# Output matmuls in groups of two, and inverse sums turned in half arrays, in a two-layer kernel

**Profile.** One profiled execution on the slowest core, in us unless ns is written; L12 is line 12 of the kernel. 1 busy time (PEld: TensorE's weight loads), 2 busy tenths in 40 slices (PEclk: granted clock), 3 DMA queues, 4 the chain that ended last, 5 costly groups with the idle time before them and its releaser, 6 DMA issues.

```text
span 245.8 us, 4498 instructions; the slowest of 8 cores (244.1 to 245.8 us)
## 1 busy us (share of the span) xinstructions
PE 224.0 (91%) x1674; PEld 146.4 (60%) x1674; DVE 189.1 (77%) x319; ACT 148.6 (60%) x334; POOL 110.9 (45%) x120
## 2 busy tenths in 40 slices
PE   7779999799999999999999877969999999997795
PEld 7457654546455464746567654757576675655585
DVE  2687775948676766868648799889979899589993
ACT  2758665666668494868571894966558485623420
POOL 6350661240601010101011759794987959776542
PEclk9889999999999999999999999997999999999999
DMA  6940022030110000000000000011031200253101
GB/s 162 327 166 0 3 89 85 1 88 0 54 34 3 0 0 4 1 3 0 3 0 4 0 0 0 3 44 43 0 107 24 85 0 4 37 183 96 30 0 43
DMA packets 5652, 10.61 MB, mean 43 GB/s; under 512 B 888, under 2 KB 1400, under 8 KB 5632
## 3 DMA queue, kind: packets, MB, share of 16 engines
q1 hardware_dynamic: 5632, 10.34, 14.3%
HBM read 9.27 MB, written 0.28 MB: 39 GB/s over the span
## 4 chain that ended last, share of the span: by engine, by line
PE 53%; DVE 25%; issue 9%; ACT 5%; DMA 5%; POOL 1%; SPq 0%; DVEq 0%; ACTq 0%; POOLq 0%
PE PS L408 9%; PE PS L973 7%; DVE NMAX L667 5%; PE PS L62 5%; PE PS L63 5%; PE PS L64 5%; PE PS L383 5%; PE PS L367 4%; PE PS L987 3%; DVE PT L673 3%; DVE HL L68 3%; DMA WRAW<-w_qkv 3%; DMA GT<-gate_scratch 2%; PE PS L394 2%; DVE QP L1216 2%
## 5 line engine op out<-in xcount | busy, mean ns | idle before, releaser
L564 ACT ACTIVATE PR<-PS,NMAX 128x512 f32<-128x512 f32 x64 | 43.4, 684 | 32.7 <-DVE NMAX L667 32.7
L334 POOL TENSOR_SCALAR RB<-RINV 128x512 f32<-128x512 f32 x8 | 4.9, 617 | 77.3 <-DVE RINV L681 77.3
L667 DVE TENSOR_REDUCE NMAX<-PS 128x2 f32<-128x1024 f32 x32 | 38.9, 1218 | 0.6 <-PE PS L367 0.2
L68 DVE TENSOR_TENSOR HL<-HB,HH 128x512 fp32r<-128x512 f32 x32 | 32.5, 1019 | 6.9 <-POOL HH L1406 6.6
L1151 ACT ACTIVATE HB<-PS,CONST 128x512 f32<-128x512 f32 x32 | 22.0, 692 | 19.3 <-PE PS L64 17.0
L1137 ACT ACTIVATE A<-PS 128x512 f32<-128x512 f32 (+3 forms) x64 | 24.6, 439 | 14.5 <-PE PS L973 14.5
L673 DVE COPY PT<-PS 128x512 f32<-128x512 f32 x32 | 21.9, 684 | 14.9 <-PE PS L383 14.9
L383 PEld LDWEIGHTS PS<-ident,PR 64*128 64x128 f32 x512 | 18.6, 139 | 20.8 <-issue 19.5
L367 PE MATMUL PS<-QK 64*128 64x512 f32 x192 | 30.2, 418 | 0.0
L408 PE MATMUL PS<-PT,V 128*64 128x512 f32 x112 | 29.8, 615 | 0.3 <-DVE X L756 0.3
L1433 POOL TENSOR_TENSOR A<-A,causal 128x512 f32<-128x512 f32 x16 | 25.0, 1564 | 7.8 <-ACT A L1137 7.8
(11 more groups left out here) (224 smaller groups left out, 482.9 us busy)
## 6 DMA issues: line engine op xcount, KB each, us to landing
W1R<-w SPq DMA_DIRECT2D x8, 256.0 KB, 2.7
W2R<-w SPq DMA_DIRECT2D x8, 256.0 KB, 3.0
GT<-gate_scratch SPq DMA_DIRECT2D x8, 256.0 KB, 4.0
WRAW<-w_qkv SPq DMA_DIRECT2D x3, 512.0 KB, 6.5
QP<-QT SPq DMA_DIRECT2D x12, 64.0 KB, 2.0
WO<-w_o SPq DMA_DIRECT2D x1, 512.0 KB, 8.8
X<-x SPq DMA_DIRECT2D x1, 256.0 KB, 3.4
RAW<-w_qk SPq DMA_DIRECT2D x1, 256.0 KB, 9.2
```

The costliest lines, as they stand in the source:

```text
L68: return nc.vector.tensor_tensor(lo, src, hi.bitcast(F32), ALU.subtract)
L564: last = nc.scalar.activation(PR[:, c % 2, s, :], PS[:, 2 * (c % 2) + s, :], ACT.Exp, bias=NMAX[:, c % 2, s:s + 1], accum_out=RSUM[:, c // ...
L667: nc.vector.tensor_reduce(NMAX[:, c % 2, :], PS[:, b:b + 2, :], AX.X, ALU.max, negate=True).then_inc(max_ready, 1)
```

**Starting point.**

| what | value |
|---|---|
| median of 3 timed runs | 249.62 us |
| lowest of them | 248.57 us |
| the profiled execution's own time | 247.62 us |
| its span, slowest core (all cores) | 245.8 us (244.1 to 245.8) |
| PE, TensorE matmul, busy | 224.0 us, 91% |
| DVE, VectorE | 189.1 us, 77% |
| ACT, ScalarE | 148.6 us, 60% |
| POOL, GpSimd | 110.9 us, 45% |
| granted TensorE clock, by core | 0.979 to 0.993 |
| chain of work that ended last | PE 53%, DVE 25%, issue 9%, ACT 5% |

**Reference program.**

```python
xn = layernorm(x)
q = einsum('bsm,hmd->bhsd', xn, kernel[0])      # likewise k, v
attn = softmax(einsum('bhsd,bhtd->bhst', q, k) / (64 * 64 * 16))
out = einsum('bhst,bhtd->bhsd', attn, v)        # then one product with WO
x = x + out @ WO + receptance_ffn(xn)           # layer 0
xn = layernorm(x)
x = x + linear_attention(xn) + expert_ffn(xn)   # layer 1
```

**Modification.** The output matmuls of a pair run as blocks 0 and 1 after the third scores and blocks 2 and 3 after the fourth, with the key projection between the groups. The inverse sums are turned in two 64-row halves, written to two banks, and copied from both by one ScalarE instruction; the waits ahead of them are changed to match.

```diff
--- before.py
+++ after.py
@@ -267,9 +267,9 @@
             q = i * P + r * DH
             return PT[n % 2][:, :, :, q:q + DH].rearrange("p s t q -> p (s t) q")
 
-        def inverse_bank(n):
-
-            return 4 if n + 1 < PAIRS else 1
+        def inverse_banks(n):
+
+            return slice(4, 6) if n + 1 < PAIRS else slice(1, 4, 2)
 
         def sync(sp):
             sp.dma_start(X[:], x).then_inc(x_in, 16)
@@ -388,10 +388,14 @@
                 pe.wait_ge(rb_ready, n + 1)
                 if n + 1 < PAIRS:
                     pe.wait_ge(ta_copied, TILES * (n + 1))
+                    pe.wait_ge(tb_copied, TILES * (n + 1))
                 else:
-                    pe.wait_ge(exp_ready, UNITS - 1)
+                    pe.wait_ge(exp_ready, UNITS)
+                banks = PS[:, inverse_banks(n), 0:TILES * DH]
                 for t in range(TILES):
-                    last = nc.tensor.transpose(PS[:, inverse_bank(n), cols(t)], RB[:, t, :, :].rearrange("p s d -> p (s d)"), ident[:])
+                    for r, rows in enumerate(HALVES):
+                        last = nc.tensor.transpose(banks[:, r, t * DH:(t + 1) * DH], RB[rows, t, :, :].rearrange("p s d -> p (s d)"),
+                                                   ident[rows, rows])
                 last.then_inc(r_ready, 1)
 
             def outputs(n, t):
@@ -500,16 +504,16 @@
                     for f in range(2 * FB):
                         last = nc.tensor.matmul(PS[:, 7, cols(f)], RAW1[:, f, :], centre[:], start=True, stop=True)
                     last.then_inc(qk1_ready, 1)
-                outputs(n - 1, 0)
                 turn(c)
                 scores(n, 2)
+                outputs(n - 1, 0)
                 outputs(n - 1, 1)
                 if n + 2 < PAIRS:
                     pe.wait_ge(q_split, n + 3)
                     project((WKH, WKL), n + 2, 7, k_ready)
-                outputs(n - 1, 2)
                 turn(c + 1)
                 scores(n, 3)
+                outputs(n - 1, 2)
                 outputs(n - 1, 3)
                 turn(c + 2)
             def last_outputs(half, bank):
@@ -576,7 +580,9 @@
                 act.wait_ge(r_ready, n + 1)
                 if n:
                     act.wait_ge(o_scaled, n)
-                nc.scalar.activation(RT[:], PS[:, inverse_bank(n), :], ACT.Copy).then_inc(r_copied, 1)
+                nc.scalar.activation(RT[:].rearrange("p (t r q) -> p r t q", r=2, q=DH),
+                                     PS[:, inverse_banks(n), 0:TILES * DH].rearrange("p r (t q) -> p r t q", q=DH),
+                                     ACT.Copy).then_inc(r_copied, 1)
 
             act.wait_ge(cleared, 1)
             nc.scalar.activation(WARM[:], WARM[:], ACT.Sqrt)
```

**Effect.** Slower: a run takes 1.6% more time than it did.

The changed kernel took 253.59 us in the median of 4 runs (252.57 to 253.93), the kernel before 249.64 us beside it (median of 4). The ratio is 1.0164 with a 95% interval of 1.0102 to 1.0225: slower by about 1.6%, by more than the measurement is uncertain, and outside the forecast range. Whether it is more than 2% stays open, as the interval reaches past that. One of the four runs of either kernel (253.59 and 257.53 us) was in a slower state and is left out of the ratio.

A forecast was written before the change was run, and what follows sets the result against it. The prediction took a ScalarE-VectorE loop, nearly as long as TensorE's queue, to bound the kernel: 0.47 us delay against 0.45 us slack, about zero per middle pair, last pair perhaps 0.5 less 0.2, giving 250.0 us, range 246.3 to 252.3.

The forecast's parts named there:

- Joined output blocks save 0.44 us in a middle pair: Layer 0's pair loop, TensorE: two adjacent output blocks take 1.94 us, separate ones 1.08 each; two joinings save 0.44 us.
- Halves save another 0.20 us of TensorE's time: Inverse sums in layer 0's pairs: four full transposes take 0.63 us, halves an estimated 0.43, so TensorE gains 0.20 us.
- The copy of the inverse comes 0.47 us later: ScalarE, middle pair: inverse sums also wait for ScalarE's copy, so the inverse's copy begins near 90.3 instead of 89.84 us.
- A slack of 0.45 us absorbs that, so a middle pair stays as it was: ScalarE-VectorE loop: 0.45 us between the key's high and low halves offsets the 0.47 us delay, about zero per middle pair.
- Seven like pairs: Layer 0's pair loop: about zero per middle pair; the slower case counts 0.68 us in each of seven pairs.
- The last pair costs perhaps 0.5 us, and the last inverse gives 0.2 back: Last pair: no query projection hides the 0.60 us inverse copy, costing perhaps 0.5 us; the last inverse returns 0.2.
- The named slower case: New wait not absorbed: 0.68 us in each of seven pairs, 0.6 more in the last, 255.0 us; over 2% slower: 0.07.

**Why the prediction was wrong.**

The main cause of the 1.6% is the bank that the second half of the inverse sums goes to. Turned in halves they go to banks 4 and 5, and bank 5 is emptied by ScalarE's copy of the turned scores, so TensorE waits 0.86 us for it where it waited 0.16 us for VectorE's copy of bank 4. With the second half sent to the free bank 6 instead, and nothing else changed from the second pair on, the wait was gone and the kernel took 0.9962 of the time before instead of 1.0164. So a second bank by itself cost nothing that can be measured; the late reader of bank 5 did. The halves alone, in the old order, made it 1.0216; the new order alone made it 0.9938.

The prediction said "no change", 250.0 us; it was 253.59 us. Point by point:

- *Joined output blocks save 0.44 us in a middle pair.* Near in size, partly by luck: the new order alone took 13.10 us for a middle pair against 13.50 us, 0.40 less. But from start to start the four output blocks fell from 4.05 to 3.73 us, so joining gave 0.32 us; the rest is a wait ahead of a turn that shrank by about 0.2 us, less some 0.14 us of idle time that came up ahead of the pair's first turn. The Trainium skill, "TensorEngine Tiling (Array Packing)", section "Key Properties", says that a change of the tiling mode drains TensorE. The trace is in line with that: two output blocks take 2 x 1.08 us apart and 1.94 us together.
- *Halves save another 0.20 us of TensorE's time.* Wrong. The records are shorter, 0.46 us (the prediction's own estimate was 0.43) against 0.63, but from the start of the inverse sums to the start of the projection behind them it is 0.39 us either way (before, 89.17 to 89.56; changed, 90.92 to 91.31). What counts here for TensorE's queue is start to start, not the length of a record. The projection's line before:

```profile
89.56 0.48 PE L62 MATMUL PS<-XH,WQL 128*128 128x512 f32 x1
```

- *The copy of the inverse comes 0.47 us later.* Right in kind and size: it started 1.23 us after the start of ScalarE's preceding copy, against 0.70 us, 0.53 later.
- *A slack of 0.45 us absorbs that, so a middle pair stays as it was.* This step failed in its reason, though the miss is small: a middle pair took 13.65 us, 0.15 more than before. The gap between the key's high half and its low half was set by TensorE's turn, which stands behind the inverse sums in TensorE's queue. In the old order it therefore moved back with them: with the halves alone the gap was 0.63 us and a middle pair took 0.73 us more than before. The faster order had used the gap up: with the order alone the middle pair is down to 13.10 us and the gap to 0.04 us. On top of that the delay went in whole (13.65 - 13.10 = 0.55 us). The prediction counted one slack against the delay and left TensorE's gain to be lost for free.
- *Seven like pairs.* This step failed most. The first inverse sums waited 1.38 us for ScalarE where they had waited for nothing, which put 1.25 us more between them and the product ahead of them; the stretch to the second was 0.26 us shorter, so 0.99 us of that was left. The pair without a key projection (sixth to seventh) has nothing of that slack: 13.04 us against 12.35 us, of which the order alone makes 0.14 us. The first inverse sums and the product ahead of them, before and then changed:

```profile
32.76 1.16 PE L487 MATMUL PS<-WRKV,KEY 128*128 128x128 f32 x8
34.05 0.65 PE L394 MATMUL PS<-ident,RB 128*128 128x128 f32 x4
```

```profile
33.06 1.16 PE L491 MATMUL PS<-WRKV,KEY 128*128 128x128 f32 x8
35.60 0.46 PE L397 MATMUL PS<-ident,RB 64*128 64x64 f32 x8 [1.38 <-ACT PT L576]
```

- *The last pair costs perhaps 0.5 us, and the last inverse gives 0.2 back.* The price of the missing cover was right: the order alone made the last pair 0.48 us longer (11.32 against 10.84 us), and on the one core whose clock held in the changed kernel it cost 11.08 - 10.84 = 0.24 us. What the step left out is the clock. On the other seven it fell, with a granted clock of 0.72 over 117 to 123 us on the slowest, and there the last pair cost 12.55 - 10.84 = 1.71 us. With an output block put back ahead of that one turn it took 10.36 us, and the kernel's ratio was 1.0094 instead of 1.0164, with overlapping intervals.

The sum on the slowest core: -0.26 + 4 x 0.15 + 0.69 + 1.71 = 2.74 us from the first inverse sums to the last, and 1.25 us ahead of the first, some 4.0 us. The medians differ by 3.95 us, but the spans of these two profiled cores differ by 6.0 us, so the agreement with the medians doesn't prove every term. Of the rest, 1.75 us lies behind layer 0, where the program is the same: from the warming transposes to the end it took 117.3 us on the slowest core of the profile after and 115.6 us before. That goes with the clock. Over all cores of the six profiles, a core that kept a granted clock of 1.00 in the first 60 us of that stretch took 113.7 to 114.4 us for it, and one with 0.91 to 0.97 took 114.9 to 117.3 us; before, two of eight cores kept it, after, none. Why it fell on more cores isn't shown.

The named slower case (0.68 us in every pair, 255.0 us) was the closer one in its number, by luck: in the changed kernel the wait cost a middle pair 0.15 us net, and the rest of the loss stood ahead of the first inverse sums, in the stretch without a key projection and in the last pair. It came true with the halves alone, where every middle pair took 0.73 us more.

**What to carry to other kernels.**

Before a result is spread over another buffer, ask who empties that buffer and how late: a wait added for a second reader sits on that reader's chain, and here it closed a circle (ScalarE's copy, TensorE's turn, ScalarE's next copy). A slack can be spent once: if one half of a change speeds up the engine that made the slack, it isn't there for the other half. Cost the first, the last and every odd turn of a loop by themselves, since cover that exists in the middle may be missing there.

**What the hardware showed that was not expected.**

In the profiled executions TensorE's clock fell where two of its waits lay close together, and not where one stood alone. With 0.89 us, a short burst and then 0.78 us idle, seven of eight cores lost clock in the changed kernel, and the pair took 12.5 to 12.7 us against 11.08 us on the core that kept its clock. On the slowest core the granted clock was 0.72 over 6 us, a mixture of the two levels of 1.2 and 2.4 GHz, and the scores took 1.66 us instead of 0.95. With the 0.78 us wait behind one of 0.2 us or none (the order alone, and bank 6 in place of bank 5), or the 0.89 us wait alone (the halves alone, and the changed kernel with an output block put back ahead of the last pair's first turn), the last pair took the same on all eight cores of each profile within 0.05 us, without any such stretch. The Trainium skill, "TensorE: Matmul & The Clock Gate", section "Part 1: The HAM clock gate", says that the gate goes by how busy TensorE has recently been. The rows agree so far as the fall came right behind two idle stretches, on seven of eight cores. Why the eighth kept its clock with the same waits stays open, and each kernel has one profiled execution.

Turning 128 x 128 blocks in two 64-row halves instead of whole gave TensorE nothing ahead of a projection: 0.39 us start to start for the eight halves as for the four whole ones. Elsewhere it gave a little: behind the last inverse sums the next product started 0.35 us after them instead of 0.49, and in a middle pair ScalarE's copy of the inverse started 0.50 us after their start instead of 0.67. What makes the difference isn't shown. The Trainium skill, "TensorEngine Tiling (Array Packing)", section "Restrictions and Gotchas", says that different row tiles write to different PSUM banks and cannot use one bank at the same time. No run here wrote both halves to one bank, but it is the choice of that second bank which cost the time: 1.0164 of the time before with bank 5, 0.9962 with bank 6.
